# Attention with a fixed issue order, routers merged into the stages before them, combination weights by DMA, and a moved scaling in the recurrence

### What is the reference?

```
# layer 0 mixer: causal attention, 16 heads of 8
scores = einsum('bhqd,bhkd->bhqk', q, k) / sqrt(8); scores[future] = -inf
out = softmax(scores) @ v;  x += out @ wo + bo
# layer 0 experts: 16 routed (top 2, softmax weights) and 2 shared
x += sum_e comb[:, e] * ((silu(xn @ wg_e) * (xn @ wu_e)) @ wd_e) + shared
# layer 1 mixer: a memory (two matrices, a gain) trained by clipped gradient
# steps with momentum, then read out
for chunk in 16 chunks of 64 tokens:
    grads = grad(loss)(mem, chunk); clip = min(1 / norm(grads), 1)
    surp = eta * surp - clip * grads;  mem = beta * mem + surp
x += q + rmsnorm(silu(q @ w0.T) @ w1.T) * gain
# layer 1 experts: 16 routed (top 4, sigmoid scores plus bias) and 1 shared
```

### Which lines change?

Attention follows a string of steps, one letter for each score chunk, ring fill and value product of a unit. Row maxima of the first 512 queries are taken by a plain reduction over two or four heads at once (6 per unit in place of 16), after a matmul that adds the mask in the ring. Score chunks are no longer masked: GpSimd sets the future entries of each diagonal block of probabilities to zero after the exponential (8 per unit), and value products wait for it; there are three buffers of probabilities. Output projection, norm and router 0 become one software pipeline by group, and so do memory read, norm and router 1. The combination weights are stored to DRAM in fp32 and come back, broadcast over partitions, by DMA into four slots. In the recurrence the scaling of the old memory moves from the start of a step to its end, and four filling matmuls are issued in place of five.

```diff
+UNIT_ORDER = ("SFSSFpSSFSFSSFPSFSSSFSPSSFSSSFSPSFSPSFSSFPFS"
+              "SSFSFSFSFSSPSFFSSSFPSFSSFSPSFSSFSPSFSPPSSF")
+CHUNK, FILL_RING, VALUES, LAST_VALUES = "S", "F", "P", "p"
...
-        probs = m.sb("probs", [P, 2, HEAD_GROUP, GROUP])
+        probs = m.sb("probs", [P, 3, HEAD_GROUP, GROUP])
...
+                    for r, (half, j) in enumerate(ROUND_LIST):
+                        if j < half * TILES:
+                            continue
+                        lo = j * P - half * GROUP
+                        pool.wait_ge(exp_done, CHUNKS * u + HEAD_GROUP * (r + 1))
+                        settle(pool, settled)
+                        block_ = probs[:, r % 3, :, lo:lo + P]
+                        nc.gpsimd.affine_select(out=block_, in_=block_, pattern=[[0, HEAD_GROUP], [1, P]], compare_op=ALU.is_ge,
+                                                fill=0.0, base=0, channel_multiplier=-1).then_inc(masked, 1)
...
+            def reduced(G, p, heads, i):
+                dve.wait_ge(ring_filled, G + 1)
...
+                nc.vector.reduce_max(maxima[:, p, 0, heads[0]:heads[-1] + 1, i], src, mybir.AxisListType.X).then_inc(ring_read, 1)
...
+            def scores_for(G, p, slot, heads, i):
+                wait(pe, ring_read, G - 1)
...
+                for n, g in enumerate(heads):
+                    at = n * stride
+                    nc.tensor.matmul(ring[p][:, at:at + width], q_stack[0:72, slot, 0, g, i * P:(i + 1) * P],
+                                     k_stack[0:72, slot, g, 0:width], start=True, stop=False)
+                    mm = nc.tensor.matmul(ring[p][:, at + i * P:at + width], w["future_bf"][:], w["ident_bf"][:],
+                                          start=False, stop=True)
...
-                        if diagonal:
-                            mm = nc.tensor.matmul(score_ps[n % 3][:, lo:lo + P], w["ident_bf"][:], w["future_bf"][:],
-                                                  start=False, stop=True)
...
+                        if j >= half * TILES:
+                            pe.wait_ge(masked, DIAGONAL * u + (r if half == 0 else r - TILES) + 1)
...
+            for g in range(GROUPS + 2):
+                if g >= 2:
+                    route.take_logits(dve, g - 2)
+                if g < GROUPS:
...
+                    route.statistics(dve, g)
+                if g >= 2:
+                    route.choose(dve, g - 2)
+                if g < GROUPS:
+                    route.scale(dve, g)
...
-                            nc.tensor.matmul(comb_ps[:], spread[:, c], comb3_v[:, g], start=True,
-                                             stop=True).then_inc(comb_shown, 1)
...
+                        for e in range(per):
+                            src = comb_v[g, per * c + e:per * c + e + 1]
+                            sp.dma_start(comb_rows[each * e:each * e + each, slot], src.to_broadcast([each, GROUP])).then_inc(comb_loaded[slot], 16)
...
-FILL = 5
+FILL = 4
...
-                if c:
-                    act.wait_ge(S["w1_new"], c)
-                    act.wait_ge(S["base_ready"], c)
-                    nc.scalar.activation(older[:], mems[(c + 1) % 2][:], ACT.Copy, scale=fades[:, 1, c:c + 1]).then_inc(S["older_ready"], 1)
...
+                if c + 1 < STEPS:
+                    act.wait_ge(S["base_ready"], c + 1)
+                    nc.scalar.activation(older[:], mems[c % 2][:], ACT.Copy, scale=fades[:, 1, c + 1:c + 2]).then_inc(S["older_ready"], 1)
```

More of the change, by code:

```diff
@@ L287, in _ @@
             batches(pe, body)
[L290 to L316, removed]
+DIAGONAL = 2 * TILES
+EARLY, LATE, ROWS, OUT = "reduce", "max", "rows", "out"
+TASKS = [(LATE, 4, (0,)), (EARLY, 2, (0, 1)), (LATE, 5, (0,)), (EARLY, 1, (0, 1, 2, 3)),
+         (LATE, 4, (1,)), (LATE, 7, (0,)), (LATE, 7, (1,)), (EARLY, 3, (0, 1)),
+         (LATE, 6, (0,)), (LATE, 6, (1,)), (EARLY, 2, (2, 3)), (LATE, 7, (2,)),
+         (LATE, 5, (1,)), (EARLY, 0, (0, 1, 2, 3)), (OUT, 1, ()), (EARLY, 3, (2, 3)),
+         (OUT, 0, ()), (ROWS, 0, ()), (LATE, 6, (2,)), (LATE, 5, (2,)),
+         (LATE, 4, (2,)), (LATE, 7, (3,)), (LATE, 4, (3,)), (LATE, 6, (3,)),
+         (LATE, 5, (3,)), (ROWS, 1, ())]
+UNIT_ORDER = ("SFSSFpSSFSFSSFPSFSSSFSPSSFSSSFSPSFSPSFSSFPFS"
+              "SSFSFSFSFSSPSFFSSSFPSFSSFSPSFSSFSPSFSPPSSF")
+CHUNK, FILL_RING, VALUES, LAST_VALUES = "S", "F", "P", "p"
+COPY_SECOND, COPY_FIRST = 4, 20
+ENTRIES = len(TASKS)
+FIRST = ENTRIES - 3
 CHUNKS = 48
@@ L322, with order_fits @@
 LOADS = 13
+def order_fits(order):
+    return [order.count(step) for step in (CHUNK, FILL_RING, VALUES, LAST_VALUES)] == [CHUNKS, ENTRIES, ROUNDS - 1, 1]
 def attention_stage(nc, keep, w, io):
-    tasks, places = attention_schedule()
-    assert len(tasks) == ENTRIES
-    out0_at, out1_at = tasks.index(("out", 0)), tasks.index(("out", 1))
+    kinds = [(kind, n) if kind in (ROWS, OUT) else (kind, n, heads) for kind, n, heads in TASKS]
+    out0_at, out1_at = kinds.index((OUT, 0)), kinds.index((OUT, 1))
+    rows_at = [kinds.index((ROWS, half)) for half in range(HALVES)]
+    maxima_end = [max(n for n, t in enumerate(kinds) if t[0] == kind) for kind in (EARLY, LATE)]
+    assert order_fits(UNIT_ORDER)
     LAST_UNIT = HEAD_GROUPS * BATCH - 1
@@ L405, in put_rows @@
             def put_rows(u, h, half):
-                made = entry(u - 1, tasks.index(("rows", half))) + 1
+                made = entry(u - 1, rows_at[half]) + 1
                 if isinstance(u, int) and u == 0:
-                    made = first_maxima.index(("rows", half)) + 1
+                    made = first_maxima.index((ROWS, half)) + 1
                 sp.wait_ge(ring_read, made)
@@ L561, in maximum, with rows @@
                 mm.then_inc(ring_filled, 1)
[L563 to L565 removed]
+            def scores_for(G, p, slot, heads, i):
+                wait(pe, ring_read, G - 1)
+                width = (i + 1) * P
+                stride = GROUP if len(heads) == 2 else width
+                for n, g in enumerate(heads):
[4 more added lines that the diff above has]
+                                          start=False, stop=True)
+                mm.then_inc(ring_filled, 1)
+            def rows(G, p, half, par, since):
+                pe.wait_ge(ring_read, G - since)
                 nc.tensor.matmul(ring[p][0:HEAD_GROUP * TILES, 0:P],
@@ L578, in _ @@
             for G, t in enumerate(first_maxima):
-                if t[0] == "max":
-                    maximum(G, G % 2, 0, t[1], t[2])
+                if t[0] == LATE:
+                    maximum(G, G % 2, 0, t[2][0], t[1])
+                elif t[0] == EARLY:
+                    scores_for(G, G % 2, 0, t[2], t[1])
                 else:
-                    rows(G, G % 2, t[1], 0)
+                    rows(G, G % 2, t[1], 0, 0)
             pe.wait_ge(ones_loaded, 16)
@@ new lines, in score, with fill @@
+                        nc.tensor.matmul(score_ps[n % 3][:, lo:], k_stack[0:STACK, h, g, j * P:(j + 1) * P],
+                                         q_stack[0:STACK, h, half, g, lo:],
+                                         start=True, stop=True).then_inc(scored, 1)
+                    def fill(k, u=u, b=b, h=h, final=final):
+                        t = kinds[k]
+                        G, p = entry(u, k), (FIRST + k + shift(u, k)) % 2
+                        if k == 0 and not final:
+                            if h < 3:
+                                pe.wait_ge(stack_loaded[h + 1], LOADS * 16 * (b + 1))
+                            else:
+                                pe.wait_ge(stack_loaded[0], LOADS * 16 * (b + 2))
+                        if t == (OUT, 1):
+                            if final:
+                                G, p = entry(u, 0), FIRST % 2
+                            if not (isinstance(u, int) and u == 0):
+                                out(G, p, u - 1, 1)
+                        elif t == (OUT, 0):
+                            out(entry(u, 1) if final else G, (FIRST + 1) % 2 if final else p, u, 0)
+                        elif final:
+                            return
+                        elif t[0] == LATE:
+                            maximum(G, p, (h + 1) % 4, t[2][0], t[1])
+                        elif t[0] == EARLY:
+                            scores_for(G, p, (h + 1) % 4, t[2], t[1])
+                        else:
+                            rows(G, p, t[1], (h + 1) % 2, rows_at[t[1]] - maxima_end[t[1]] - 1)
@@ new lines, in body @@
+                    chunk = filled = round_ = 0
+                    for step in UNIT_ORDER:
+                        if step == CHUNK:
+                            score(chunk)
+                            chunk += 1
+                        elif step == FILL_RING:
+                            fill(filled)
+                            filled += 1
+                        elif step == VALUES:
+                            values(round_)
+                            round_ += 1
```

(193 more changed lines are left out.)

535 lines of the change are left out of this document (234 added, 301 removed).

### What does the profiler show before the change?

The page is one execution under the profiler, slowest core; times in us unless marked ns, Lnnn a source line. Parts: engine busy times, 40 slices in busy tenths (PEclk is TensorE's granted clock), DMA queues, the critical chain, the costliest instruction groups (busy, mean ns, idle before and its releaser), DMA issues. The chain is left out here.

```text
span 1697.3 us, 24366 instructions
## 1 busy us (share of the span) xinstructions
PE 1317.6 (78%) x7220; PEld 735.2 (43%) x7220; DVE 956.8 (56%) x2776; ACT 705.8 (42%) x1651; POOL 235.9 (14%) x198
## 2 busy tenths in 40 slices
PE   3762999999989999975569956578777765399997
PEld 1320233333333333334436645556566544256655
DVE  5433677677767777713434449666666533454553
ACT  1331366666656666650142215545544431321221
POOL 3331000000000000003220016411111173200000
PEclk9775599999989999995579978799999885599999
DMA  3115411221111221001000000000000000000000
GB/s 97 56 56 95 132 30 29 50 37 30 30 30 30 48 39 29 2 7 44 1 1 1 0 0 0 1 1 1 1 1 1 1 0 0 1 7 7 12 12 12
DMA packets 40446, 39.56 MB, mean 23 GB/s; under 512 B 8685, under 2 KB 37678, under 8 KB 39182
## 3 DMA queue, kind: packets, MB, share of 16 engines
q1 hardware_dynamic: 40334, 38.20, 10.3%
HBM read 29.46 MB, written 8.39 MB: 22 GB/s over the span
## 5 line engine op out<-in xcount | busy, mean ns | idle before, releaser
L486 DVE CUSTOM_DVE_ANT_0 attn_junk<-attn_ring,w_causal 128x896 bf16<-128x896 f32 (+7 forms) x512 | 374.8, 757 | 148.3 <-PE attn_ring L559 89.1
L469 ACT ACTIVATE attn_probs<-attn_score_ps 128x512 f32<-128x512 f32 (+3 forms) x768 | 345.5, 491 | 253.9 <-PE attn_score_ps L627 177.5
L559 PE MATMUL attn_ring<-attn_k_stack,attn_q_stack 72*128 72x512 bf16 (+3 forms) x768 | 221.1, 348 | 61.1 <-DMA attn_q_stack<-qk_parts 29.0
L623 PE MATMUL attn_score_ps<-attn_q_stack,attn_k_stack 74*128 74x512 bf16 (+3 forms) x768 | 230.7, 337 | 5.5 <-issue 3.8
L602 PE MATMUL attn_out_ps<-attn_probs,attn_V_slot 128*32 128x512 f32 (+3 forms) x1536 | 170.5, 517 | 7.1 <-ACT attn_probs L469 4.7
L1055 ACT ACTIVATE ffn_gated<-ffn_gate_ps 128x512 f32<-128x512 f32 x112 | 66.9, 597 | 236.0 <-PE ffn_gate_ps L1030 236.0
L559 PEld LDWEIGHTS attn_ring<-attn_k_stack,attn_q_stack 72*128 72x128 bf16 x768 | 61.6, 99 | 219.7 <-DVE attn_maxima L486 138.2
L1083 DVE TENSOR_TENSOR ffn_product<-ffn_up_ps,ffn_gated 128x512 f32<-128x512 f32 x96 | 66.3, 690 | 145.1 <-PE ffn_up_ps L1033 145.1
L1030 PE MATMUL ffn_gate_ps<-xT,w_ffn_gate 128*128 (+1 forms) x224 | 117.2, 604 | 12.1 <-PEq L80 12.1
L1033 PE MATMUL ffn_up_ps<-xT,w_ffn_up 128*128 (+1 forms) x224 | 116.1, 600 | 0.0
L623 PEld LDWEIGHTS attn_score_ps<-attn_q_stack,attn_k_stack 74*128 74x128 bf16 x768 | 74.7, 99 | 86.2 <-ACT attn_probs L469 40.6
(11 more groups left out here) (280 smaller groups left out, 1959.0 us busy)
## 6 DMA issues: line engine op xcount, KB each, us to landing
attn_k_stack<-qk_parts SPq DMA_DIRECT2D x48, 192.0 KB
qk_parts<-in_qk_parts_sb SPq DMA_DIRECT2D x16, 384.0 KB, 2.9
attn_q_stack<-qk_parts SPq DMA_DIRECT2D x64, 64.0 KB
attn_q_stack<-qk_parts SPq DMA_DIRECT2D x32, 96.0 KB
x<-in_x SPq DMA_DIRECT2D x8, 256.0 KB, 4.9
attn_q_stack<-qk_parts SPq DMA_DIRECT2D x64, 32.0 KB
out_x_in<-in_x SPq DMA_DIRECT2D x64, 32.0 KB, 2.0
out<-ffn_result SPq DMA_DIRECT2D x64, 32.0 KB, 1.8
```

The lines of the kernel that those rows point to most:

```text
L469: nc.scalar.activation(probs[:, r % 2, g, lo:], score_ps[n % 3][:, lo:], ACT.Exp, scale=HEAD_DIM ** -0.5).then_inc(exp_done, 1)
L486: nc.vector.tensor_tensor_reduce(out=junk[:, G0(G) % 2, 0:width], in0=ring[G0(G) % 2][:, 0:width], in1=w["causal"][:, SEQ - width:SEQ], sc ...
L559: mm = nc.tensor.matmul(ring[p][:, c:c + width], q_stack[0:72, slot, i // TILES, g, i % TILES * P:(i % TILES + 1) * P], k_stack[0:72, slot ...
L623: mm = nc.tensor.matmul(score_ps[n % 3][:, lo:], k_stack[0:STACK, h, g, j * P:(j + 1) * P], q_stack[0:STACK, h, half, g, lo:], start=True, ...
```

### How long did it take before?

| | us |
|---|---|
| median of three | 1693.97 |
| the profiled execution | 1699.27 |
| its span in the profile | 1697.3 |
| TensorE, matmul / weight load busy | 1317.6 / 735.2 |
| VectorE busy | 956.8 |
| ScalarE busy | 705.8 |
| GpSimd busy | 235.9 |

### What was expected?

Bounds taken: TensorE in attention, serial passes in both router stretches, ScalarE's wait in the recurrence, weight-spreading matmuls in the experts. Savings 33 + 36 + 30 + 20 + 20 = 139 us gave about 1553 us, range 1505 to 1605.

### Did it help?

Change in run time: -12.4%.

The changed kernel takes 1490.2 us (median of four, 1484.54 to 1494.78). Against the kernel before on the same chip (1700.08 us) the ratio is 0.8764, 95% interval 0.8723 to 0.8805. The profiled span is 1488.5 us, 208.8 us less than before.

| stage | before, us | after, us | difference | forecast |
|---|---|---|---|---|
| attention | 614.6 | 533.4 | -81 | -20 |
| output projection, norm, router 0 | 121 | 80.5 | -40 | -33 |
| memory read, norm, router 1 | 136 | 100.5 | -36 | -36 |
| recurrence | 253.5 | 222.5 | -31 | -30 |
| experts 0 and 1 | 331.8 | 311 | -21 | -20 |

The account below looks back on a forecast made before the run.

Parts of the forecast that it names:

- The merged routers: Output projection through router 0, memory read through router 1: one pipeline each, 88 and 100 us, 33 and 36 less.
- the moved scaling in the recurrence: Recurrence: forming the faded old memory at the step's end, where ScalarE idles, frees about 2 us in 15 steps, 30 us.
- the combination weights by DMA: Expert stages: 96 matmuls spreading the weights, 36.9 us busy, leave TensorE; counted as 20 us because they overlap their neighbours.
- Attention gives about 20 us: Attention: loses 512 mask matmuls of 225 ns, gains 256 in the early maxima; claimed worth about 20 us.
- fewer VectorE instructions matter little while TensorE binds: Attention: TensorE busy 548 of 614 us, VectorE second with 410, so fewer VectorE instructions should matter little.
- The masks are worth half of 106.8 us: Attention: half of 106.8 us of mask matmuls, overlapped, claimed as about 20 us.
- The other side: Attention: GpSimd's mask stalls TensorE each diagonal round, 128 at 1.5 us, eating 190 us, about 1745; chance of slower 0.04.

### Why was the prediction wrong?

The forecast was 1553 us, 1505 to 1605; the kernel took 1490.2 us. The direction was right, the size of one term was not. With the whole attention stage put back as before and all else as changed, the kernel took 1567 us, against 1700 us before. So the changes outside attention gave 133 us and attention 77 us, where the forecast had 119 and 20.

- *The merged routers save 33 and 36 us, the moved scaling in the recurrence 30 us, the combination weights by DMA 20 us.* These sizes came out: 40, 36, 31 and 21 us by the stages of the two profiles. Two of them were partly luck. The merged stretches were priced at VectorE's old work, 42 and 49 us, plus 46 and 51 us of small operations and waits; its work rose to 54 and 67 us, and what came on top was only 26 and 34 us. In the expert stages about half of the 36.9 us of matmuls was a guess at their overlap; TensorE's busy time there fell by 23 us (318 to 295).
- *Attention gives about 20 us, by the mask matmuls that go, and fewer VectorE instructions matter little while TensorE binds.* This is the step that failed: attention gave 77 us. TensorE's busy share, 548 of 614 us, was read as a TensorE full of work. It was not: in two units of 69.5 us its weight loads waited 19.9 us for VectorE to free one of the two buffers of the ring, while matmuls in flight still counted as busy for the most part (TensorE's matmul row stood idle for VectorE only 3.7 us there). The Trainium skill, page "Perfetto Trace Analysis", says in its opening note that matmul busy time "is a bad metric, because matmuls are pipelined", where one judges how close a kernel is to roofline; the trace agrees, with 64.4 of 69.5 us busy beside those 19.9 us of waits.
- The main cause of the gain that was missed is therefore the size and the order of the ring's entries: 58 of the 77 us. With the reductions over several heads, their list of tasks and a third buffer of probabilities alone, under the old rule for the order and with the masks on TensorE, the kernel took 1536 us, 31 us less than with the old attention (ratios to the kernel before 0.9219 and 0.9035), and the waits for the ring fell to 9.8 us in two units. The searched order on top took it to 1507 us (0.8877, 27 us) and the waits to 2.0 us. Moving the masks of the score chunks to GpSimd took it to 1490 us (0.8764, 19 us).
- These are steps along one path, and the parts depend on each other. With the same reductions, the zeroing on GpSimd and the old rule, but the value products two chunks later, the kernel took 1530 us; from there the searched order is worth 40 us and not 27.
- *The masks are worth half of 106.8 us, overlapped, about 20 us.* That is 256 masks net, 512 that go less 256 that come, at 225 ns each and then cut by a guess. In the full stream one mask costs 54 ns (3.46 us for 64 in two units), so 256 net make 14 us (an estimate). In the run all 512 that leave the score chunks gave 17 to 19 us, and the 256 that the reductions bring into the ring, 14 us at the same price, are already inside the 31 us above. The sign was right, and the term was the smaller part of the story.
- *The other side: value products that wait for GpSimd, 1.5 us in each of 128 rounds, 1745 us.* The mechanism is real, the price was half of that. With the order made by the old rule and the zeroing on GpSimd the kernel took 1636 us, and TensorE stood 68.9 us for the zeroing; with the same order and the masks on TensorE it took 1536 us, so the zeroing cost 99 us more than the masks there, 0.78 us a round. With the value products two chunks later in the same rule it took 1530 us and TensorE stood 0.6 us. The searched order puts the value products of six of the eight diagonal rounds of a unit four to eight chunks behind the exponentials and those of the last two rounds two and three chunks behind; TensorE stood 1.5 us for the zeroing in the whole run, so the price was not paid.
- What stays open: the reductions' own price under the searched order. With single maxima put into the same places the kernel took 1680 us, but there the fills came in bursts of up to four and the granted clock in attention was 0.72, so the run mixes causes. The third buffer of probabilities and the new list of tasks were not tried apart; in the trace before, no exponential waited for a buffer.

### What carries over to other kernels?

Before calling an engine the bound by its busy share, add up what its queue waits for in the steady state, weight loads included: here waits of 19.9 us in a loop of 69.5 us stood under a busy share of 93%. They are not all there to be won: larger entries and the searched order took 17.9 us of them out, with the masks still on TensorE, and the loop became 7.8 us shorter, with more masks in it and other waits in their place. When a helper engine is put into a chain, move its consumer back by the helper's latency in the same change; here two chunks decided over 106 us. An order searched for one list of tasks need not be good for another (1680 us with single maxima in the same places): take it over together with its tasks, or search again.

### What was not expected of the hardware?

A short pause cost far more than its length, and not the same in each kernel. At one turn of attention's loop over batches TensorE waits for nothing that the profile shows, in the kernel before as in the changed one; in the changed one so does VectorE (timeline, before):

```profile
477.33 0.39 PE L623 MATMUL attn_score_ps<-attn_q_stack,attn_k_stack 74*128 74x512 bf16 x1 [3.75 <-issue]
```

After:

```profile
430.41 0.60 PE L651 MATMUL attn_score_ps<-attn_q_stack,attn_k_stack 74*128 74x512 bf16 x1 [3.07 <-issue]
...
434.93 0.82 DVE L491 CUSTOM_DVE_ANT_0 attn_junk<-attn_ring,w_causal 128x640 bf16<-128x640 f32 x1 [6.96 <-issue]
```

The stretches around the pause after show the granted clock (the third column from the end):

```profile
418.00:426.00 8.00, 8.00 (x59) 2.83 (x61) 6.62 (x15) 5.37 (x14) 1.91 (x3) 1.00 0.01 1
426.00:435.30 9.30, 5.63 (x39) 1.84 (x27) 1.61 (x5) 3.01 (x8) 1.13 (x3) 0.72 0.30 77
435.30:444.00 8.70, 8.18 (x34) 3.25 (x34) 5.59 (x10) 3.25 (x9) 1.34 (x3) 0.50 0.38 65
444.00:452.50 8.50, 8.50 (x42) 2.58 (x42) 4.54 (x6) 3.90 (x10) 1.08 (x2) 0.50 0.00 0
```

In the changed kernel the clock fell from its upper level (2.4 GHz) to the lower (1.2 GHz) after 3.07 us of an idle TensorE and stayed there until about 457 us, though TensorE was busy again. Two units took 74.4 us there instead of 58.3 us: 16 us for a pause of 3. In the kernel before the pause was 3.75 us, the clock was low from about 478 to 488 us only, and two units took 77.3 us instead of 69.4 to 71.8. In the changed kernel with the masks on TensorE the pause was 3.15 us, the clock was low to about 449 us, and two units took 70.9 us instead of 61.7. So pauses of much the same length kept the clock low for 10 to 27 us; what decides how long, and what held the engines back at the turn, was not tried.

This bears on two numbers above. The changed kernel loses 8 to 11 us more at this turn than the kernel before, so its steady state gains more than the 81 us by which attention's stretch is shorter in the two profiles. And it loses 7 us more there than with the masks on TensorE, which is a part of why the masks gave 17 us in the run and not the 28 us that 512 masks at 54 ns each would make.
